# Early operand loads for two attentions, and their output work moved behind the last searches

**Profiler page.** The page is one execution under the profiler, slowest core; times in us unless marked ns, Lnnn a source line. Parts: engine busy times, 40 slices in busy tenths (PEclk is TensorE's granted clock), DMA queues, the critical chain, the costliest instruction groups (busy, mean ns, idle before and its releaser), DMA issues. The chain is left out here.

```text
span 2235.5 us, 32233 instructions
## 1 busy us (share of the span) xinstructions
PE 1869.5 (84%) x11012; PEld 828.2 (37%) x11023; DVE 1581.5 (71%) x2682; ACT 1339.6 (60%) x2763; POOL 181.4 (8%) x394
## 2 busy tenths in 40 slices
PE   0664669999999999968767589994799999999977
PEld 0453412222222222226545473331344444444436
DVE  5896569999999999925399637774466666666624
ACT  0551636888888888854444346881455656565642
POOL 3001400000000000003000120001000000000001
PEclk9886778999999999988877769996899999999997
DMA  1000050010100101020000104664423333333211
GB/s 51 1 0 29 14 129 17 20 33 21 35 21 26 27 20 35 6 60 1 1 1 1 36 1 148 201 203 133 121 78 121 105 120 107 118 107 117 79 44 45
DMA packets 81479, 135.88 MB, mean 61 GB/s; under 512 B 16685, under 2 KB 66182, under 8 KB 73626
## 3 DMA queue, kind: packets, MB, share of 16 engines
q1 hardware_dynamic: 77766, 132.53, 20.5%
q10 hardware_dynamic: 3552, 1.32, 0.3%
HBM read 88.42 MB, written 45.38 MB: 60 GB/s over the span
## 5 line engine op out<-in xcount | busy, mean ns | idle before, releaser
L1449 ACT ACTIVATE p_probs<-banks 128x512 f32<-128x512 f32 (+3 forms) x1792 | 874.6, 554 | 330.1 <-PE banks L1350 319.7
L1350 PE MATMUL banks<-p_q,p_k 51*128 51x512 bf16 (+8 forms) x2560 | 707.9, 352 | 18.7 <-issue 7.0
L1406 DVE TENSOR_REDUCE p_rowmax<-banks 128x1 f32<-128x1024 f32 x512 | 603.5, 1220 | 51.8 <-PE banks L1326 37.1
L1326 PE MATMUL banks<-p_k,p_q 48*128 48x512 bf16 (+4 forms) x1792 | 529.0, 371 | 52.8 <-DMA p_k<-second_k_parts 20.0
L1410 DVE CUSTOM_DVE_ANT_0 p_masked_scores<-banks,p_unmasked 128x896 f32<-128x896 f32 (+7 forms) x512 | 380.9, 757 | 249.0 <-issue 188.5
L1368 PE MATMUL banks<-p_probs,p_v 128*32 128x512 f32 (+3 forms) x3584 | 433.2, 560 | 6.2 <-ACT p_outs L1419 5.4
L1350 PEld LDWEIGHTS banks<-p_q,p_k 51*128 51x128 bf16 (+2 forms) x2560 | 232.6, 97 | 506.3 <-ACT p_probs L1449 329.6
L1326 PEld LDWEIGHTS banks<-p_k,p_q 48*128 48x128 bf16 (+1 forms) x1792 | 130.0, 96 | 199.8 <-DVE p_rowmax L1406 67.6
L1368 PEld LDWEIGHTS banks<-p_probs,p_v 128*32 128x32 f32 x3584 | 73.9, 108 | 135.9 <-issue 85.0
L662 PE MATMUL banks<-ident,p_h_u 128*128 128x128 f32 (+1 forms) x192 | 45.2, 425 | 80.0 <-DVE p_h_u L609 80.0
L1355 PE MATMUL banks<-mask_kq,ident_bf 128*128 128x128 bf16 x512 | 111.3, 221 | 0.0
(11 more groups left out here) (210 smaller groups left out, 2049.6 us busy)
## 6 DMA issues: line engine op xcount, KB each, us to landing
p_q<-second_q_parts SPq DMA_DIRECT2D x96, 320.0 KB
p_k<-second_k_parts SPq DMA_DIRECT2D x96, 320.0 KB
second_k_parts<-p_parts SPq DMA_DIRECT2D x32, 384.0 KB, 2.6
second_q_parts<-p_parts SPq DMA_DIRECT2D x32, 384.0 KB, 2.6
attention_out<-p_outs SPq DMA_DIRECT2D x256, 18.0 KB
p_k<-first_k_parts SPq DMA_DIRECT2D x64, 64.0 KB
p_rows<-attention_out SPq DMA_DIRECT2D x32, 128.0 KB, 5.1
first_k_parts<-p_parts SPq DMA_DIRECT2D x32, 96.0 KB, 1.9
```

Source lines behind the costliest of these rows:

```text
L1326: last = nc.tensor.matmul(big[:, find_bank(i, n) + half, 0:w], operand(qe, s, 0, j, r, q0, q0 + P), operand(ke, s, 0, j, r, c0, c0 + w), s ...
L1350: last = nc.tensor.matmul(big[:, score_bank(slot), c0 - half * BANK:BANK], operand(ke, s, c, j, r, kt * P, (kt + 1) * P), operand(qe, s, c ...
L1406: nc.vector.tensor_reduce(rowmax[:, x, at:at + 1], src[:, 0:w], AX.X, ALU.max, negate=True).then_inc(found, FOUND)
L1449: nc.scalar.activation(probs[:, n % PROBS, heads[u % HG], c0:BANK], big[:, score_bank(slot), c0:BANK], ACT.Exp, scale=scale).then_inc(exp_ ...
```

**Timings so far.**

| | us |
|---|---|
| Time, median of 3 runs | 2241.05 (2240.0 to 2247.55) |
| Profiled execution: time, span | 2237.6, 2235.5 |
| PE busy | 1869.5 (84%) |
| VectorE (DVE) busy | 1581.5 (71%) |
| ScalarE (ACT) busy | 1339.6 (60%) |
| DMA moved | 135.88 MB, mean 61 GB/s |

**Computes.**

```python
x = x + 0.5 * _L0_ffn_ref(_layernorm(x, axis=-1), L0_ffn_w_gate, L0_ffn_w_up, L0_ffn_w_down)
x = x + _L0_attn_ref(_layernorm(x, axis=-1), L0_attn_Wq, ...)
x = x + 0.5 * _L0_ffn_ref(_layernorm(x, axis=-1), L0_ffn_w_gate, L0_ffn_w_up, L0_ffn_w_down)
x = x + 0.5 * _L1_ffn_ref(_layernorm(x, axis=-1), L1_ffn_W, L1_ffn_b, ...)
x = x + _L1_attn_ref(_layernorm(x, axis=-1), L1_attn_W_kv, ...)
x = x + 0.5 * _L1_ffn_ref(_layernorm(x, axis=-1), L1_ffn_W, L1_ffn_b, ...)

# both attentions, per head (the second with a causal mask)
scores = jnp.einsum('bhqd,bhkd->bhqk', q, k) * scale
attn = jax.nn.softmax(scores, axis=-1)
out = jnp.einsum('bhqk,bhkd->bhqd', attn, v)
# then out @ Wo; in the first block a second layer norm, relu feed-forward and residual follow
```

**Change tried.** It has five parts.

- Operands: the slot tiles of q and k, their semaphores and their loads live outside the attention stage. The split stage, after its first batch's stores have landed, issues the loads of groups 0 and 1 between its later stores (per_unit is 3 in the first, 1 in the second). The attention no longer loads these groups.
- The planner no longer holds back finds of group 1 in the causal attention.
- First attention: a Drain object does spread, scale, project, add and layer norm moments of batches 0 to 2 after the last find, between the remaining score units, in the four PSUM banks that the finds used. Its loads are issued at half groups 9, 17 and 25. The stage behind it does only the last batch's part, beside the feed-forward. The residual add moves from GpSimd to VectorE.
- Second attention: a LastStage object does the same for batches 0 to 2, and in addition the linear step of batches 0 and 1, in the tail; the rest follows in the same block. Its tiles lie in operand slots that are free by then.
- The stages split, attention and output are merged: four barriers with semaphore clears fewer.

The functions of Projection (load_sums, invert, spread, normalize, project, add) are those of before, moved. In the diff's core, normalize, turn, copy, make, add and store are those of the last stage of before, now methods.

```diff
+        class Operands:
...
+            def load(self, e, g, c, x, strip, m, part, n):
+                a, s = self.a, g % SLOTS
+                src = parts_dram[a.name, "qk"[x]][g, part:part + n, :, :].rearrange("p d (q n) -> q (p d) n", q=a.strips)
+                p0 = 64 * strip + m * a.dims
+                e.dma_start((self.qe, self.ke)[x][s][c][p0:p0 + n * a.dims, :, :].rearrange("p j s -> p (j s)"),
+                            src[strip]).then_inc(self.operands_in[s][c], 16)
+
+        def cut_units(ph, jobs, local, ops, latents=None):
...
             cut = [n for n in range(NU) if not latent(n)]
+            first_batch = len(cut) // B
+            early_pieces = [(g, *piece) for g in range(ops.early) for piece in ops.load_pieces]
+            per_unit = -(-len(early_pieces) // (len(cut) - first_batch - 2))
...
+                    fetched = 0
                     for n in cut:
                         b, job, half = units[n]
...
+                        if cuts(n + 1) == first_batch:
+                            for s in range(DEPTH):
+                                stores = sum(len(units[x][1]["rows"]) for x in cut[s:first_batch:DEPTH])
+                                wait(sp, parts_out[s], stores * 16)
+                        if n > cut[first_batch - 1]:
+                            for _ in range(per_unit):
+                                if fetched < len(early_pieces):
+                                    ops.load(sp, *early_pieces[fetched])
+                                    fetched += 1
                     for s in range(DEPTH):
                         stores = sum(len(units[n][1]["rows"]) for n in cut[s::DEPTH])
                         sp.wait_ge(parts_out[s], stores * 16)
...
+        class Drain:
+
+
+
+            BATCHES = 3
+            SPREAD = [4, 10, 19]
+            PROJECT = [8, 17, 27]
...
+            def loads_at(self, i):
+
+                return [i // (2 * NG) - 1] if i > 2 * NG and i % (2 * NG) == 1 else []
+
+            def load_batch(self, sp, b):
+                self.out.load_sums(sp, b)
+                self.out.load_rows(sp, b)
...
+            def tensor(self, pe, units):
+
+                for b in range(self.BATCHES):
+                    if units == self.SPREAD[b]:
+                        self.out.spread(pe, b)
+                    if units == self.PROJECT[b]:
+                        self.out.project(pe, b)
...
+            def finish(self, dve):
+                self.out.invert(dve, 0)
+                self.out.invert(dve, 1)
+                self.out.normalize(dve, 0)
+                self.out.invert(dve, 2)
+                self.out.add(dve, 0)
+                self.mid.moments(dve, 0)
+                self.out.normalize(dve, 1)
+                self.add_residual(dve, 0)
+                self.mid.offset(dve, 0)
+                self.out.add(dve, 1)
+                self.mid.moments(dve, 1)
+                self.out.normalize(dve, 2)
+                self.add_residual(dve, 1)
+                self.mid.offset(dve, 1)
+                self.out.add(dve, 2)
+                self.mid.moments(dve, 2)
+                self.add_residual(dve, 2)
+                self.mid.offset(dve, 2)
...
+        class LastStage:
...
+            LOADS_AT = 4 * 2 * NG - 3
...
+            def loads_at(self, i):
+                return [0, 1, 2] if i == self.LOADS_AT else []
+
+            def load_batch(self, sp, b):
+                self.out.load_sums(sp, b)
+                self.out.load_rows(sp, b)
...
+            def store(self, sp, b):
...
+            def finish_sync(self, sp):
+                self.load_batch(sp, B - 1)
+                for b in range(B):
+                    self.store(sp, b)
+                sp.wait_ge(self.stored, 16 * B)
...
+            def scalar(self, act, units):
+
+                if units == 21:
+                    self.normalize(act, 0)
+                if units == 28:
+                    self.copy(act, 0)
+                if units == 31:
+                    self.normalize(act, 1)
+                if units == 38:
+                    self.copy(act, 1)
+
+            def finish_scalar(self, act):
+                self.normalize(act, 2)
+                self.copy(act, 2)
+                self.normalize(act, 3)
+                self.copy(act, 3)
...
+            def tensor(self, pe, units):
...
+                if units == 3:
+                    self.out.spread(pe, 0)
+                if units == 7:
+                    self.out.project(pe, 0)
+                if units == 9:
+                    self.out.spread(pe, 1)
+                if units == 13:
+                    self.out.project(pe, 1)
+                if units == 15:
+                    self.out.spread(pe, 2)
+                if units == 24:
+                    self.out.project(pe, 2)
+                if units == 26:
+                    self.turn(pe, 0)
+                if units == 32:
+                    self.make(pe, 0)
+                if units == 36:
+                    self.turn(pe, 1)
+                if units == 42:
+                    self.make(pe, 1)
+
+            def finish_tensor(self, pe):
+                self.turn(pe, 2)
+                self.make(pe, 2)
+                pe.wait_ge(self.copied, 3)
+                self.out.spread(pe, 3)
+                pe.wait_ge(self.added, 3)
+                self.out.project(pe, 3)
+                self.turn(pe, 3)
+                self.make(pe, 3)
...
+            def finish(self, dve):
+                self.out.invert(dve, 0)
+                self.out.invert(dve, 1)
+                self.out.normalize(dve, 0)
+                self.out.invert(dve, 2)
+                self.out.add(dve, 0)
+                self.out.normalize(dve, 1)
+                self.mid.moments(dve, 0)
+                self.out.add(dve, 1)
+                self.out.normalize(dve, 2)
+                self.mid.offset(dve, 0)
+                self.mid.moments(dve, 1)
+                self.mid.offset(dve, 1)
+                self.out.add(dve, 2)
+                self.mid.moments(dve, 2)
+                self.mid.offset(dve, 2)
+                self.add(dve, 0)
+                self.add(dve, 1)
+                self.out.invert(dve, 3)
+                self.add(dve, 2)
+                self.out.normalize(dve, 3)
+                self.out.add(dve, 3)
+                self.mid.moments(dve, 3)
+                self.mid.offset(dve, 3)
+                self.add(dve, 3)
...
+        def attention(a, ops, drain=None):
...
-                        if x / NFIND <= cur + inside + a.ahead and brought:
+                        if x / NFIND <= cur + inside + a.ahead:
                             ready["F"] = found_at[x - FIND_SLOTS] + 60 if x >= FIND_SLOTS else 0.0
...
-                        for piece in load_pieces:
-                            load(sp, 0, *piece)
+                        if drain is not None:
+                            drain.load_weights(sp)
...
                         if not a.causal:
-                            for piece in load_pieces:
-                                load(sp, 1, *piece)
                             store_rowmax(sp, 0)
...
+                            if drain is not None and drain.loads_at(i):
+                                for s in range(SLOTS):
+                                    sp.wait_ge(out_stored[s], len(range(s, i - 1, SLOTS)) * HG * 16)
+                                if a.causal:
+                                    sp.wait_ge(scores_ready, score_slot(first_group[i - 1] * HG))
+                                for b in drain.loads_at(i):
+                                    drain.load_batch(sp, b)
...
                                         continue
                                     sp.wait_ge(scores_ready, score_slot(n * HG) + 1)
-                                    if i < 2:
-                                        load(sp, 1, *load_pieces[n - start])
                                     if i // 2 + 2 < G:
                                         load(sp, i // 2 + 2, *load_pieces[n - start])
                         send_out(NB - 1)
                         for s in range(SLOTS):
                             sp.wait_ge(out_stored[s], len(range(s, NB, SLOTS)) * HG * 16)
+                        if drain is not None:
+                            drain.finish_sync(sp)
 
...
                                 pe.wait_ge(ones_in, 16 * SLOTS * a.strips)
+                            if drain is not None and f == len(pieces):
+                                if u == last_find + 1:
+                                    pe.wait_ge(found, NB * NFIND * FOUND)
+                                drain.tensor(pe, u - last_find)
                             if u < UNITS:
                                 score(u)
+                        if drain is not None:
+                            drain.finish_tensor(pe)
 
                     @block.vector
...
                                                                ALU.add, ALU.max,
```

(98 more changed lines are left out.)

335 lines of the change are left out of this document (178 added, 157 removed).

**Effect.** New time over old: 0.9744, so faster.

The changed kernel took 2183.51 us (median; 2182.0 to 2187.6) against 2240.53 us, a ratio of 0.9744 with a 95% interval of 0.9717 to 0.9772: 57 us faster. Run again beside a later experiment it took 2184.15 us, ratio 0.9749 (0.9728 to 0.9771). The forecast was 2189 us.

What follows compares the result with a forecast made beforehand. It took the attentions' borders, where no engine is busy, as the bound: gains of 14, 17, 11, 14 and 0 us sum to 56, less 4 for PE stalls, giving 2189 us, between 2166 and 2214.

Steps and rivals of the forecast that it cites:

- four gains: Borders of the attentions: 14 us at the second's end, 17 at the first's end, 11 at the second's start, 14 in holes.
- the end of the first attention: Feed-forward's first normalization: about 23 us of its wait and 5 of interleaved projection go, tail grows about 11; gain 17.
- the end of the second: Second attention's tail and output work: 70 us behind the tail become about 40, about 16 added in it; gain 14.
- the first start: First attention's start: the 14.6 us wait barely shrinks, as the split stage already drives DMA at 0.92; gain 0.
- 4 us had been taken off for stalls: Deduction of 4 us from the 56 us sum, for stalls of PE at the inserted work.
- PE's wait for its first operands: Second attention's start: of PE's 18.3 us wait, a barrier and the last stores keep 7; gain 11.
- The ramp's term: Second attention, around 1560 us and later: holes where group 1's finds were held back fill up; gain 14.
- The price in the tail: First attention's tail: the moved output work lengthens it by about 11 us, already counted in that border's gain of 17.
- The strongest objection: Both split stages and tails: early loads saturate DMA, in-order waits starve ScalarE, gains lost, about 2250 us; slower given 0.03.

**Why the prediction was right, and where its terms were off.**

The prediction held that the time lies at the borders of the two attentions and not in their dense middle, and gave 2189 us as a sum of four gains. Measured were 2183.5 us. The place was right: between its first and last search (VectorE's row maxima) the first attention took 634.4 us after and 635.5 before. Of the 49.7 us between the two profiled spans, the second attention's start and ramp gave 27 net (12.6 and 20.2 less 5.6 lost in its split stage), the end of the first attention 17.7 and the end of the second 6.6, and the first start gave back 2.4. The terms were less good than their sum: three were off by 5.6 to 7.4 us, two against the forecast and one in its favour, and 4 us had been taken off for stalls. That the sum came within 6 us is partly luck.

**Main cause: operands in place before the second attention starts, and a planner free to use them.** The prediction gave 11 us for PE's wait for its first operands and 14 for the empty stretches behind it, in the ramp of the second attention. The gap between the split stage and the first search went from 18.7 to 6.1 us, and the searches from 609.9 to 589.7. With the planner alone put back to its old restraint the kernel took 2197.9 us, 14 more, and a stretch of 5 us with 0.70 us of PE work returned. With the loads alone put back to the attentions' start it took 2199.0 us, 15 more: PE waited 16.8 us for operands. The ramp's term was under-sized, 14 forecast against 20.2, because the prediction counted only the holes that the planner fills. Putting the planner back cost 8 to 10 us of search time, putting the loads back 6 to 8 even with the planner free, with PE at 0.23 us of work in the five microseconds from 1525 on. Both kernels stayed far under the 609.9 us of before, with 597.8 and 595.2: early loads without the free planner shorten the searches by 12 us and the free planner without early loads by 15, the merged stages included both times, and the two together by 20 to 22. So the two parts overlap, and 4 to 7 us come with either of them. How much of this belongs to the merged stages was not separated, and in the kernel with late loads group 1 was still loaded sooner than before: up to 4 us after the first search, where the kernel before took 19 to 45 us.

**Mis-sized: what the early loads cost the second split stage.** The prediction charged the loads to the first split stage and nothing to the second. There the kernel before moves 172 to 230 GB/s, which looked like room. With 24 loads of 320 KB inside some 50 us the DMA ran at 0.87 to 0.91 and 302 to 317 GB/s, ScalarE waited 8.6 us for stores to free their slots, and the stage grew by 5.6 us, from 163.9 to 169.5; with the loads back at the attention's start it was 163.9 again, without such waits. (Over the six profiled executions with early loads the stage took 166.6 to 169.6 us; in the shortest ScalarE waited 4.7 us for stores.) The net gain up to the first search was thus 7 us, not 11.

**Right in kind: no gain at the first start.** The forecast was 0, since the DMA was already at a share of 0.92 there; the change cost 2.4 us. With late loads that stretch was 54.7 us, with early ones 58.0: at this border the early loads lose 3.3 us.

**Right: the end of the first attention.** Forecast 17, measured 17.7. The price in the tail was forecast as 11 us; the tail grew from 33.0 to 43.3 us. With the work put back in front of the feed-forward, and only its loads early, the kernel took 2200.3 us and this border 137.7 us, nearly the 138.8 of before, so the gain is the moved work itself, the inversion of the sums included. Two things in the windows go with the gain: the tail has room (PE 24.18 us of work in 30), and what follows is a feed-forward with PE at 65.68 us of 68, whose first normalization had waited 26.7 us for the serial chain of spread, scale, project, add and now comes after 4.9 us of idle time. Which of the two counts for more was not tested.

**Wrong in mechanism: the end of the second attention.** The prediction reckoned 70 us of output work going down to 40, for 16 us more tail, a gain of 14. The 40 were 43, and the tail grew by 20.7 us, from 28.6 to 49.3: PE had 27.34 us of work in 28 there, so the added 18.2 us of PE work (45.54 less 27.34) lengthened it in full, and PE fell to 3.28 us in 4 where ScalarE, at 3.94, did the inserted normalizations between exponentials. Net 6.6. More than a mis-sized term failed, since the prediction ascribed the gain to the work in the tail. With all that work behind the tail, and only the loads early, the kernel took 2179.5 us, 4 us less than the changed one, and the border 83.5 us instead of 90.5 to 92.4. With the loads late as well it took 2191.7 us and the border 95.5, against 99.0 before. So 12.0 us come from the early loads, 3.5 from merging the stages (and from the queue that now loads the sums), and the work in the tail takes 7 to 9 us back by the profiles, 4 to 5 by the medians. Behind the tail four batches overlap (PE works 34.78 us of 49, clock 0.86); in the changed kernel little more than a single batch remains, a serial chain with PE at 20.88 us of 37 and a clock of 0.59. Two things in the traces could make up the difference. Four PE pieces of that chain (one spread, one projection, two linear products) took 3.75 to 3.78 us each, where the quickest such pieces of the kernel with the work behind the tail, at full clock, took 1.99 to 2.05; an estimate from these durations is 7 us for the clock. And the last batch's sums were inverted at 2150.85 us, but its spread began at 2154.16, behind the linear step of batch 2, with which it shares PSUM banks. How much is the clock and how much the lost overlap or this order was not separated.

The strongest objection (crowded DMA and starved ScalarE give everything back) did not come true: the crowding cost about 3 us at the first split stage and 5.6 at the second, the inserted work 7 to 9 us at the second end, against gains of some 66 us (12.6, 20.2, 17.7 and the 15.5 of the second end without the inserted work).

**What to carry to other kernels.**

Before moving work into the tail of an engine-bound stage, see whether that engine has room there and whether dense work waits behind it: here it paid where both held and cost time where neither did. Where the moved work was itself the program's end, starting its loads early and leaving the rest together, where batches overlap, was better. Moving loads forward paid where it removed a wait that ended last, but price it in the stage that takes them: there, the DMA's share with the loads added, not its share before, decided. And when a sum comes out right, look at its terms: here errors of 6 to 7 us cancelled, and one part of the change costs time that the total conceals.

**What the runs showed of the hardware.**

Loads of the second attention's operands, 40 partitions of 8 KB each, kept the DMA at a share of 0.65 and 210 GB/s for 32 us when nothing but a few small transfers ran beside them, while loads and stores together reached 317 GB/s at 0.88. On that the Trainium skill, "DMA: Bandwidth & Descriptors", section "Why a DMA increments its semaphore by 16 and not by 1", states that a transfer is spread over the largest number of engines, at most 16, that divides the outermost dimension of both sides: for 40 partitions that would be 10 of 16, or 0.63, and the trace's 0.65 agrees with it. So a steady 0.65 need not be the sign of free bandwidth for that kind of transfer.

The early loads saved the wait at the second start, but not the slow clock behind it. In the changed kernel the granted clock was 1.00 in the split stage from 1338 to 1490 us and 0.50 (the lower level, 1.2 GHz) from 1495, as PE ran out of split units; the first find came at 1502.2, yet the clock stayed at 0.50 through three stretches of 5 us with 3.88 to 4.19 us of PE work, and was 0.98 only in the stretch from 1525 on, behind one in which PE was busy throughout.

```profile
1495.00:1500.00 5.00, 1.82 (x4) 0.31 (x3) 0.00 (x0) 2.97 (x6) 0.00 (x0) 0.50 0.79 261
...
1515.00:1520.00 5.00, 4.19 (x12) 0.78 (x12) 4.69 (x11) 0.26 (x1) 0.00 (x0) 0.50 0.02 5
1520.00:1525.00 5.00, 5.00 (x15) 1.86 (x14) 2.82 (x6) 1.67 (x3) 0.00 (x0) 0.50 0.26 66
1525.00:1530.00 5.00, 5.00 (x40) 3.26 (x39) 4.17 (x7) 3.58 (x10) 0.00 (x0) 0.98 0.35 85
```
